# Masking the first distances ahead of the weights, first indices ahead of three one-hots, and a later second front

**Profile.** How to read it: one execution, slowest core, us unless ns; L and a number is a source line. 1 busy time by engine, 2 the same in 40 slices (tenths; PEclk the granted TensorE clock), 3 DMA queues, 4 the chain that set the end, 5 groups by cost and what they waited for, 6 DMA issues and landing times.

```text
span 3007.1 us, 44574 instructions
## 1 busy us (share of the span) xinstructions
PE 2362.3 (79%) x10848; PEld 1189.6 (40%) x10848; DVE 2566.4 (85%) x9185; ACT 1979.2 (66%) x5169; POOL 2078.5 (69%) x2084
## 2 busy tenths in 40 slices
PE   4543667787878888788877888789887888889897
PEld 2322333343433444334443444334443444444344
DVE  2798689988999999998999999998999999996542
ACT  1234546567866788568865688668775778777664
POOL 1077777777777777777777777777777777777600
PEclk7655789999999999999999999999999999999997
DMA  2022344444443444444443444444443444444521
GB/s 69 27 62 61 89 125 118 116 122 125 123 129 108 132 117 119 126 114 139 123 131 102 125 123 122 131 112 134 124 113 107 120 128 121 136 120 137 144 84 29
DMA packets 440337, 337.49 MB, mean 112 GB/s; under 512 B 184400, under 2 KB 402192, under 8 KB 440080
## 3 DMA queue, kind: packets, MB, share of 16 engines
q1 hardware_dynamic: 372176, 197.46, 22.9%
q0 software_dynamic: 66560, 136.45, 17.5%
q10 hardware_dynamic: 1344, 0.72, 0.1%
HBM read 299.84 MB, written 34.60 MB: 111 GB/s over the span
## 4 chain that ended last, share of the span: by engine, by line
PE 32%; DVE 31%; POOL 15%; issue 13%; ACT 8%; DMA 1%; SPq 0%; DVEq 0%; ACTq 0%; POOLq 0%
POOL rows L487 14%; PE acc L693 11%; DVE dprob L1194 6%; DVE kvo L1205 4%; PE L L682 4%; PE L L697 3%; DVE hots L1162 2%; ACT turned L901 2%; PE S L504 2%; PE X L497 2%; DVE besti L1062 2%; ACT dprob L877 2%; PE X L655 2%; DVE bestf L1174 2%; PE X L671 2%
## 5 line engine op out<-in xcount | busy, mean ns | idle before, releaser
L487 POOL DMA_INDIRECT rows<-in_table,idx x2048 | 2047.8, 1000 | 731.4 <-issue 622.3
L693 PE MATMUL acc<-dprob,block_rows 128*128 128x512 f32 x2048 | 1085.1, 615 | 9.9 <-issue 8.4
L1194 DVE SCALAR_TENSOR_TENSOR dprob<-L,dprob 128x512 f32<-128x512 f32 x1024 | 697.9, 683 | 241.4 <-ACT dprob L877 138.0
L877 ACT ACTIVATE dprob<-L 128x512 f32<-128x512 f32 x1024 | 613.6, 600 | 304.8 <-PE L L682 279.5
L901 ACT ACTIVATE turned<-rows,wgt 128x128 f32<-128x128 f32 x2048 | 705.6, 496 | 71.7 <-DMA rows<-in_table,idx 65.0
L682 PE MATMUL L<-tile,spread 128*128 128x512 bf16 x1024 | 402.6, 393 | 252.5 <-DVE dprob L1194 237.7
L693 PEld LDWEIGHTS acc<-dprob,block_rows 128*128 128x128 f32 x2048 | 398.8, 198 | 86.7 <-issue 36.2
L697 PE MATMUL L<-tile,spread 128*128 128x512 bf16 x1024 | 400.6, 391 | 25.7 <-ACT dprob L877 25.5
L1205 DVE TENSOR_REDUCE kvo<-turned 128x128 f32<-128x2048 f32 x128 | 291.5, 2277 | 18.5 <-ACT turned L901 18.3
L682 PEld LDWEIGHTS L<-tile,spread 128*128 128x128 bf16 x1024 | 103.1, 101 | 493.0 <-DVE dprob L1194 265.3
L671 PE MATMUL X<-ident,hots 128*128 128x128 bf16 x2048 | 167.5, 241 | 120.7 <-DVE hots L1164 82.7
(11 more groups left out here) (143 smaller groups left out, 2916.5 us busy)
## 6 DMA issues: line engine op xcount, KB each, us to landing
block_rows<-in_dense SPq DMA_DIRECT2D x256, 256.0 KB
tile<-split SPq DMA_DIRECT2D x1024, 64.0 KB
rows<-in_table,idx POOLq DMA_INDIRECT x2048
kvp<-kept SPq DMA_DIRECT2D x32, 512.0 KB
split<-stage SPq DMA_DIRECT2D x32, 384.0 KB
rel<-in_rel SPq DMA_DIRECT2D x8, 1024.0 KB, 6.4
kept<-kvo SPq DMA_DIRECT2D x128, 64.0 KB
kept<-dkv SPq DMA_DIRECT2D x64, 128.0 KB
```

The lines of the kernel that those rows point to most:

```text
L487: pool.indirect_dma_start(rows[:, G % SLOTS, s, :], None, d["table"], bass.IndirectOffsetOnAxis(idx[b % 2][:, t, k:k + 1], 0)).then_inc(ro ...
L693: mm(acc[:, :], block_rows[:, k % RING, j, :], dprob[v % 3][:, :], start=(v % NCHUNK == 0), stop=(v % NCHUNK == NCHUNK - 1)).then_inc(bloc ...
L877: fn(dprob[n % 3][:, :], at.bank("L", n)[:, :], ACT.Exp).then_inc(at.free("L", n), 1)
L1194: V.scalar_tensor_tensor(mine[:, :], at.bank("D", v)[:, :], float(TOPK) + 0.5, mine[:, :], ALU.is_gt, ALU.mult).then_inc(at.free("D", v), 1)
```

**Old kernel.**

| | us |
|---|---|
| median of 3 runs | 3012.89 (3009.33 to 3015.94) |
| profiled execution, time | 3008.98 |
| profiled execution, span | 3007.1 |
| distances `rel` of block 0, from issue to landing | 7.3 |
| first masking, start to end | 18.56 to 22.0 |
| first transposes of the masked distances | 22.14 |
| masking of block 1 on DVE, between stages of block 0's first tile | 3.3 |
| first indirect gather on POOL, start | 145.2 |
| last indirect gather on POOL, start | 2845.9 |
| DVE busy, 145 to 200 us | 53.9 of 55 |
| DVE busy, whole span | 2566.4 (85%) |
| PE / ACT / POOL busy, whole span | 2362.3 / 1979.2 / 2078.5 |

**Computes.**

```python
mask = adj_mat & ~eye                                            # token part
weighted = jnp.where(mask, rel_dist, 0)
neighbor_feats = jnp.einsum('bij,bjd->bid', weighted, neighbor_embed[ids]) * w_rd
h = silu(layernorm(concat([atom_embed[ids], neighbor_feats]) @ w1 + b1)) @ w2 + b2
h = h + attention(layernorm(h))                                  # one causal head of 64 with rope
x = layernorm(h)                                                 # product-key part, 8 heads
sim = jnp.einsum('pbnhd,pkhd->pbnhk', x @ Wq_pk, pk_keys)        # 2 x 64 keys
scores, idx = top_k(sim, 16)
score = scores[0][..., :, None] + scores[1][..., None, :]
final_scores, pk_idx = top_k(score, 16)
ind = (idx[0] + 64 * idx[1]) taken at pk_idx, + 4096 * head
k = einsum('bnhk,bnhkd->bnhd', softmax(final_scores), keys_table[ind])
v = einsum('bnhk,bnhkd->bnhd', softmax(final_scores), values_table[ind])
h = h + causal_attention(x @ Wq, k, v) @ Wo
```

**Change tried.** The load of `ident` and `noteye` gets a semaphore of its own. PE and DVE wait for that one; DVE masks block 0's distances at once, and only then waits for the rest of the weights. PE and ACT wait for the rest at the stages that first read it. For block 0 alone the order of stages in `top` is another: one one-hot, the two index groups, then the other three one-hots, with ACT's copies and widenings moved to match. The front of block 1 is spread over 0.2 to 1.0 of body -1 instead of 0.0 to 1.0.

```diff
+SECOND_FRONT_AT = 0.2
...
 STAIR_AT = {"hots1": 0, "hots2": 1, "hots3": 2, "eq0": 3}
+WIDE_AT = {"hots0": 0, "hots1": 1}
+TOP_FIRST = TOP[:TOP.index("hots0")] + ["hots0", "eq0", "idx0", "eq1", "idx1", "hots1", "hots2", "hots3", "wgt"]
+STAIR_AT_FIRST = {"eq0": 0, "hots2": 1, "hots3": 2, "wgt": 3}
+WIDE_AT_FIRST = {"worth": 0, "hots0": 1}
+def top_names(b):
+    return TOP if b else TOP_FIRST
...
-        line += even(("front", c + 2), len(FRONT), FRONT_AT if c > 0 else 0.0, 1.0, 3)
+        line += even(("front", c + 2), len(FRONT), FRONT_AT if c > 0 else SECOND_FRONT_AT if c < 0 <= c + 1 else 0.0, 1.0, 3)
...
+        FIRST = ["ident", "noteye"]
+        NW = 16 * (len(w) - len(FIRST))
...
-                eng.dma_start(dst, d[n]).then_inc(weights_in, 16)
+                eng.dma_start(dst, d[n]).then_inc(first_in if n in FIRST else weights_in, 16)
...
                     at.wait_free(pe, *key, "nbr")
+                if b == 0:
+                    pe.wait_ge(weights_in, NW)
                 rows_out("h", xT, w["w1"][:, :])
...
-            pe.wait_ge(weights_in, NW)
+            pe.wait_ge(first_in, 16 * len(FIRST))
...
                 yield from s.to("nbr")
+                if b == 0:
+                    act.wait_ge(weights_in, NW)
                 copy((*key, "nbr"), xT[D:P, :], at.bank(*key, "nbr")[D:P, :], scale=w["wrd"][D:P, 0:1])
...
-            act.wait_ge(weights_in, NW)
...
+            def mask_own(b):
...
+                return n
+
+            def mask_rest(b, n):
                 wait(n)
                 dve.wait_ge(adj_in, b * 16 + 16)
...
                 yield from s.to("mask0")
+                if b:
+                    n = mask_own(b)
+                yield from s.to("mask1")
+                if b:
+                    mask_rest(b, n)
...
-                for hd in range(DH):
+                def one_hots(hd):
...
-                for h in range(DH, H, 2):
+
+                def indices(h):
...
+                early = DH if b else 1
+                for hd in range(early):
+                    yield from one_hots(hd)
+                for h in range(DH, H, 2):
+                    yield from indices(h)
+                for hd in range(early, DH):
+                    yield from one_hots(hd)
...
+            dve.wait_ge(first_in, 16 * len(FIRST))
+            mask_rest(0, mask_own(0))
             dve.wait_ge(weights_in, NW)
```

More of the change, by code:

```diff
@@ L52, with stair_at, wide_at @@
 STAIR_AT = {"hots1": 0, "hots2": 1, "hots3": 2, "eq0": 3}
+WIDE_AT = {"hots0": 0, "hots1": 1}
[4 more added lines that the diff above has]
+    return TOP if b else TOP_FIRST
+def stair_at(b):
+    return STAIR_AT if b else STAIR_AT_FIRST
+def wide_at(b):
+    return WIDE_AT if b else WIDE_AT_FIRST
 SLOT_STAGES = 4
@@ L110, in stage_uses @@
         t, k = divmod(k, len(TOP))
-        if TOP[k] == "drop_b":
+        name = top_names(key[1])[k]
+        if name == "drop_b":
             yield key + (t, "log"), "X"
-        if TOP[k] in STAIR_AT:
-            yield key + (t, "stair", STAIR_AT[TOP[k]]), "X"
+        if name in stair_at(key[1]):
+            yield key + (t, "stair", stair_at(key[1])[name]), "X"
     elif key[0] == "dense":
@@ L304, in tower @@
         at = Banks(banks, {n: sem("full_" + n) for n in names}, {n: sem("free_" + n) for n in names})
-        weights_in, rel_in, adj_in, ids_in, emb_in = sem("weights_in"), sem("rel_in"), sem("adj_in"), sem("ids_in"), sem("emb_in")
+        first_in, weights_in, rel_in, adj_in, ids_in, emb_in = sem("first_in"), sem("weights_in"), sem("rel_in"), sem("adj_in"), sem("ids_in"), sem("emb_in")
         rel_masked = sem("rel_masked")
@@ L326, in tower @@
         vec = sem("vec")
-        NW = 16 * (len(w) + 0)
+        FIRST = ["ident", "noteye"]
+        NW = 16 * (len(w) - len(FIRST))
         block = ctx.enter_context(nc.Block())
-        order = ["ident", "noteye"] + [n for n in w if n not in ("ident", "noteye")]
+        order = FIRST + [n for n in w if n not in FIRST]
         def load_weights(eng, names):
@@ L376, in top @@
                 for t in range(NT):
-                    s, k, here = Steps(TOP), b * NT + t, slice(t * P, (t + 1) * P)
+                    s, k, here = Steps(top_names(b)), b * NT + t, slice(t * P, (t + 1) * P)
                     yield from s.to("cat")
@@ L381, in top @@
                                  stage[:, 0:3, :, :].rearrange("p s h n -> p (s h) n")).then_inc(parts_out, 16)
-                    yield from s.to("idx0")
+                    yield from s.to("idx0" if b else "wgt")
                     at.wait_free(sp, "top", b, t, "stair", DH - 1)
@@ L661, in top @@
                 for t in range(NT):
-                    s, key = Steps(TOP), ("top", b, t)
+                    s, key = Steps(top_names(b)), ("top", b, t)
                     yield from s.to("drop_b")
@@ L665, in top @@
                     transposes((*key, "log"), [logs[:, hd, :, :].rearrange("p s k -> p (s k)") for hd in range(DH)], P)
-                    for name, hd in STAIR_AT.items():
+                    for name, hd in stair_at(b).items():
                         yield from s.to(name)
@@ L830, in top @@
                 for t in range(NT):
-                    s, key, k = Steps(TOP), ("top", b, t), b * NT + t
+                    s, key, k = Steps(top_names(b)), ("top", b, t), b * NT + t
                     yield from s.to("drop_b")
@@ L846, in top @@
                     fn(fin[:, :, :], fin[:, :, :], ACT.Exp).then_inc(fin_exp, 1)
-                    wide_at = {f"hots{c}": c for c in range(GH // 2)}
-                    for name in ("hots0", *STAIR_AT):
+                    for name in top_names(b)[s.at:]:
                         yield from s.to(name)
-                        if name in wide_at:
-                            c = wide_at[name]
+                        if name in wide_at(b):
+                            c = wide_at(b)[name]
                             h = DH + 2 * c
@@ L856, in top @@
                                ACT.Copy).then_inc(widened, 1)
-                        if name not in STAIR_AT:
+                        if name not in stair_at(b):
                             continue
-                        hd = STAIR_AT[name]
+                        hd = stair_at(b)[name]
                         if k:
@@ L952, in front @@
                     n = mark(V.tensor_tensor(own, own, w["noteye"][:, :], ALU.mult))
-                yield from s.to("mask1")
+                return n
+            def mask_rest(b, n):
                 wait(n)
@@ L958, in front @@
                 last.then_inc(rel_masked, 1)
+            def front(b):
+                s, key = Steps(FRONT), ("front", b)
+                mine = tok[:, b % 3, :, :]
+                yield from s.to("mask0")
+                if b:
[3 more added lines that the diff above has]
+                    mask_rest(b, n)
                 yield from s.to("h_")
```

**Forecast.** Two lanes bound the kernel: POOL's gathers, and DVE, PE and ACT in fixed order, at POOL's pace up to 746 us. ACT's scaling moves 9.5 plus about 3 us, 12.5 us; 3012.9 - 12.5 gives 3000 us, range 2987 to 3009.

**Outcome.** About level: a run takes 0.46% less time than it did.

| | before | after |
|---|---|---|
| median of 5 runs, us | 3015.94 (3009.33 to 3016.8) | 2999.88 (2993.17 to 3000.97) |
| ratio, 95% interval | | 0.9954 [0.9942, 0.9967] |
| profiled execution, time / span, us | 3008.98 / 3007.1 | 3000.93 / 2999.1 |
| first gather on POOL, us | 145.19 | 120.35 |
| fourth item's first gather on POOL, us | 210.31 | 195.15 |

The ratio is a fall of 13.9 us from 3015.94 (10.0 to 17.5 by the interval); the two medians of five lie 16.1 us apart, inside that interval. The two profiled executions differ by 8.1 us. Single runs of the kernel before lie up to 12 us apart (3005.73 to 3017.58 us in 23 of them), so the profiles are used for the places of events and the ratio for the worth.

The account below looks back on a forecast made before the run.

Parts of the forecast that it names:

- Masking first is worth 9.5 us at the first front: At the kernel's start, transposes begin near 12.6 us instead of 22.1, taking 9.5 us off the first front.
- The first gather starts near 119 us: On POOL, the first gather starts some 26 us earlier, near 119 us.
- Three slots fill, and the fourth item waits for ACT's first scaling: On POOL, three slots of 16 gathers last 62.6 us, then the fourth waits for ACT, a stall of some 13 us.
- The scaling moves by 9.5 us of the front and 3 us of the second front: ACT's scaling of the first gathered rows keeps its place in the order and moves 12.5 us earlier in all.
- No work is taken away later, and the gain is carried to the end: After the stall, POOL and the compute lane both go on 12.5 us ahead, to the end.
- The way to the other side: Pressed second front and three late one-hots delay later tiles; dense lane starts no earlier, time 3014 us; slower had 0.04.

**Why the prediction was right, and which of its terms were not.**

**The cause.** The gathers start earlier, and ACT's scaling of their first rows decides how much of that is kept. POOL issues 2048 indirect gathers of 1.00 us with 0.30 us between. Before the change, once begun, it never waited over 0.3 us, so what counts is when it begins and whether it stalls. The compute lane (PE, DVE, ACT in one fixed order) waits for gathered rows up to 746 us before the change and 733 us after, so POOL's lead passes into it. The change starts the first gather 24.8 us earlier, at 120.35 instead of 145.19 us. POOL then fills its three slots and stalls 10.7 us for ACT's scaling of the first item, whose end moved by 13.1 us only. Both lanes go on some 12.5 us ahead, and the median time falls from 3015.94 to 2999.88 us, ratio 0.9954 [0.9942, 0.9967], which is 13.9 us.

Two runs show it. Moving the first gather alone, by giving block 0 its first indices ahead of three one-hots and nothing else, gave 10.1 us there, a stall of 6.35 us and a ratio of 1.0000 [0.9991, 1.0008]. And the whole change with the scalings and sums of the first eight gather items put earlier in the shared order had no stall: the fourth item came 25.6 us earlier than before the change instead of 15.2, and the time fell by 20.5 us (ratio 0.9932 [0.9920, 0.9944]). So the stall took most of what was missing: without it 6.6 of the 10.9 us between the first gather's gain and the time's came back (the intervals of the two ratios just touch). Whether the earlier scalings also help a kernel without the stall was not tried.

**Forecast: 3000 us, from 12.5 us of gain; measured 2999.88 us.** Faster by over 0.2% was called likeliest and came. The forecast was set against 3012.9 us, the median of three runs of the kernel before; five gave 3015.94 us. The gain, 13.9 us by the ratio, is the fairer measure, and it is 1.4 us off. That it came so near is in part luck, since errors of over 10 us cancelled in its main term, as shown below.

**Masking first is worth 9.5 us at the first front.** Nearly: 8.5 us at the first matmul that reads weights (31.69 to 23.23 us). The step took masking to start when the distances had landed, at 9.0 us, but DVE waited for the load of `ident` up to 9.84 us, one of the two loads that the new semaphore counts. Alone this part moved the first gather by 8.8 us and gave 7.2 us.

**The first gather starts near 119 us.** It started at 120.35 us. Three one-hots (7.3 us) and the second front's DVE work (9.5 us) were counted as leaving from ahead of the first index. With the later second front but the indices in their old place, the first gather came 6.3 us later than with the whole change, and the later front had moved it by another 9.7 us beside masking first (18.6 less 8.8).

**Three slots fill, and the fourth item waits for ACT's first scaling.** Right, with the stall at 10.7 us for the 13 us forecast. Before the change POOL came to the fourth item at 210.31 us and the scaling had ended at 208.0 us, so 2.3 us were to spare and not none. The forecast put POOL there at 207.8 us, since it counted 62.6 us for three items where the trace has 65.1 us.

**The scaling moves by 9.5 us of the front and 3 us of the second front.** This sum, 12.5 us, met the measured 13.1 us only because two errors in it cancel. The later second front moved the scaling by 14.6 us and not by 3: with masking first alone it ended at 199.1 us, with the later front beside it at 184.5 us. The forecast named no row for its 3 us. What passed behind the scaling were the rope, the values' matmul and the first attention maximum. With masking first alone that maximum came at 187.52 us, ahead of the scaling's start at 188.20 us; with the later front beside it the scaling started at 179.66 us and the maximum came at 205.19 us. DVE's timelines show the same of the kernels before and after the whole change: `kP`, the rope's last step, and `negmax`, the maximum, lie ahead of the scaling's start at 197.03 us before, and behind its start at 190.01 us after:

```profile
185.72 0.69 DVE L998 TENSOR_TENSOR kP<-prob 64x512 f32<-64x512 f32 x1
...
196.35 0.28 DVE L1004 TENSOR_REDUCE negmax<-S 128x1 f32<-128x128 f32 x1
```

```profile
201.22 0.68 DVE L1031 TENSOR_TENSOR kP<-prob 64x512 f32<-64x512 f32 x1
...
209.36 0.28 DVE L1037 TENSOR_REDUCE negmax<-S 128x1 f32<-128x128 f32 x1
```

And the reordering of one-hots and indices, which was taken not to touch the scaling, made it 10.4 us later beside the later front (184.5 to 194.9 us). It changes the order of all four tiles of block 0, and the second tile's three late one-hots end just ahead of the first scaling. ACT has its copies of their sums in its list ahead of the scaling and takes them in that order: the copy at 189.84 us, the scaling at 190.01 us. With the later front and the old order of the indices the last such copy comes at 178.17 us and the scaling at 179.66 us. The Trainium skill, PSUM — Partial Sum Buffer, section Engine vs sequencer instructions, states that ScalarE's queue is strict FIFO; these rows of ACT agree with it.

**No work is taken away later, and the gain is carried to the end.** Mostly. POOL's lead over the kernel before was 12.4 us at the 37th item and 11.6 us at the last. Of the 25.6 us by which the earlier scalings moved the fourth item, 21.5 us were left at POOL's last item and 20.5 us in the time. The sum of the last item, in the profiled executions before and after, was at 2877.51 and 2870.53 us, 7.0 us apart, while the granted clock of TensorE from 2500 to 2700 us was 0.99 and 0.97. Whether the change of order or the spread of single runs took those last microseconds was not tried.

**The way to the other side**, a dense lane that starts no earlier because the second front is pressed together, didn't come: the first matmul of the dense sum on `block_rows` moved from 345.5 to 331.7 us, and the last wait for rows by 12.65 us with POOL.

**So the reordering of one-hots and indices brings nothing as it stands.** Without it the time was 2998.89 us, ratio 0.9960 [0.9947, 0.9972], not to be told from the whole change's, and the fourth item started 2.6 us earlier than with it. It may pay only together with earlier scalings, where the first gather's full lead was kept; that kernel without the reordering was not tried.

**What to carry to other kernels.**

When a producer with a ring of slots is made to start earlier, look up two times: when it starts, and when its first slot comes free. What it keeps of an earlier start is bounded by the time it had to spare there and by how far the freeing instruction moves in its engine's fixed order (here 2.1 and 13.1 us of 24.8). In these five kernels the start of the item that reuses the first slot forecast the time, and the start of the producer did not. Reordering one engine's stages also moves what other engines have queued ahead of that freeing instruction; follow that list, stage by stage, with each stage's own duration and not a mean.

**What the runs showed that was not expected.**

A part that is harmless alone can undo a part of another. The reordering of one-hots and indices alone left the end of the first scaling nearly where it was (207.3 us against 208.0): ACT began that scaling 3.7 us later, at 200.73 instead of 197.03 us, but its last quarter stood behind the second attention maximum in both kernels. Beside masking first and the later front, where those maxima had passed behind the scaling, the same reordering put its end off by 10.4 us.
